# Writing the eight experts of a mixture-of-experts phase out in a row, with their limits loaded into registers ahead

## The chip, the cores and the metric

The kernel runs on one NeuronCore of a Trainium2 chip. The five engines of the core (TensorE, VectorE, ScalarE, GpSimd and SyncE; in the profile PE, DVE, ACT, POOL and SP) each run a program of their own and meet at semaphores. TensorE's weight loads stand in the profile as an engine of their own, PEld. The metric is the device time of one launch in microseconds, as the median of several runs.

## The reference, cut to what matters

The program computes two transformer blocks on x of 4 x 1024 tokens with 256 features. The change touches the mixture of experts of the first block only:

```python
logits = flat_x @ W_router + b_router
top_vals, top_idx = jax.lax.top_k(logits, TOP_K)          # 2 of 8 experts for each of 4096 tokens
...
for e in range(NUM_EXPERTS):                              # 8
    expert_mask = jnp.any(top_idx == e, axis=-1)
    h = jax.nn.relu(flat_x @ W1[e] + b1[e])               # 256 -> 1024
    y = h @ W2[e] + b2[e]                                 # 1024 -> 256
    w = router_weights[:, e] * expert_mask.astype(x.dtype)
    final_output = final_output + y * w[:, None]
```

Ahead of it stand a causal attention and a layer norm; behind it a layer norm, an attention with 8 heads and a gated feed-forward network. None of those is edited.

## The kernel before, in words

`model_program` (L2107) runs the phases one after the other, with a barrier of all engines between them. The attention phase ends with the routing: each token's row is scattered into its two experts' stretches of `slots` in DRAM, and VectorE writes ten small whole numbers into the tile `units` in SBUF (L1028). A **unit** is 256 tokens of one expert. `units[e + 1]` is the number of units that belong to the experts before e, so expert e works on the units g from `units[e + 1]` up to `units[e + 2]`; how many that is depends on the data (here 36 units for the eight experts, four or five each). The heads phase later gathers the results by row.

`moe_phase` (L1042) is the phase of the change. In the profile its tiles carry the letter e: `ex` is the unit's input, `exT_hi` and `exT_lo` its transpose in two parts, `epsH` and `epsY` the sums in PSUM, `eh`, `eh_hi` and `eh_lo` the hidden layer, `ey` the output. Each fp32 operand is split into a rounded part (hi) and a rest (lo), and a product is three matmuls. The weights of an expert stand in one of two buffers, by its parity b: even experts use the tiles called `first_expert`, odd experts `ew_hi` and `ew_lo`.

One unit, engine by engine (`per_unit`):

- SyncE loads `ex` for unit g as soon as TensorE has transposed the unit before (L1154 to L1156).
- TensorE does 48 matmuls into four banks of `epsH` (L1218), transposes the next unit's input (L1203), and does 48 matmuls into `epsY` (L1230).
- ScalarE makes `eh_hi` and `eh` from each of the eight hidden tiles (L1256, L1257) and issues the store of the unit before.
- VectorE subtracts them to `eh_lo` (L1281), then splits the next unit's transpose (L1270, L1272), then adds the bias to `epsY` (L1286).
- GpSimd works per expert, not per unit: when the last unit of expert e - 1 is added up, it splits the weights of the expert after next into hi (CAST, L1174) and lo (TENSOR_TENSOR, L1178) and starts the load of the following ones (`prepare`).

What sets the order is written by hand in `for_units` (L1128), which SyncE, TensorE, ScalarE and VectorE each run. It is a hardware loop over four pairs of experts whose body holds both parities. At each expert the engine loads the upper limit `upto` from `units` into a register; at an even one it loads `before` as well. Then a nest of loops of 16, 8, 4 and 1 with an `If` in each runs the units (one copy of `per_unit` for each parity):

```python
with eng.Fori(0, E // 2) as pair:
    for b in range(2):
        e = 2 * pair + b
        before = upto if b else eng.value_load(units[0:1, bass.ds(e + 1, 1)], ...)
        upto = eng.value_load(units[0:1, bass.ds(e + 2, 1)], ...)
        per_expert(e, b, before, upto)
        ...
        units_from(before, GROUPS)
```

`value_load` becomes a TENSOR_LOAD, register operations and an assertion in the engine's own program, so the engine issues nothing else meanwhile. `per_expert` is a wait: TensorE's for the split weights (`lo_done`, L1207), ScalarE's and VectorE's for the bias. TensorE waits for the first `ex` and transposes it ahead of `for_units` (L1234 to L1237).

Of the kernel before, what the change touches and what calls it, by code (L numbers as in the profile page):

```python
# [1041 lines left out]
def moe_phase(nc, units, first_expert, slots, w_pack, b_pack, results, ident_dram, capacity, most_tokens):  # L1042
# [7 lines left out]
    D = slots.shape[1]  # L1050
    KD = D // P
    E, _, WN = w_pack.shape
    F = WN // (2 * KD)
    KF = F // P
# [4 lines left out]
    GROUPS = (MAX_UNITS, 8, 4, 1)  # L1059
    MOST = results.shape[0] // U - 1  # L1060
    with ExitStack() as ctx:
# [55 lines left out]
        def w1(buf, k, m):  # L1117
            return buf[:, k * F + m * P:k * F + (m + 1) * P]

        def w2(buf, k):  # L1120
            return buf[:, KD * F + k * D:KD * F + (k + 1) * D]

        def wait_alone(eng, semaphore, value):

            eng.wait_ge(semaphore, value)
            eng.sem_inc(unwatched[eng.engine], 1)

        def for_units(eng, per_expert, per_unit):  # L1128


            with eng.Fori(0, E // 2) as pair:
                for b in range(2):
                    e = 2 * pair + b
                    before = upto if b else eng.value_load(units[0:1, bass.ds(e + 1, 1)], min_val=0, max_val=MOST)
                    upto = eng.value_load(units[0:1, bass.ds(e + 2, 1)], min_val=0, max_val=MOST)
                    per_expert(e, b, before, upto)

                    def units_from(first, sizes):


                        with eng.Fori(first, first + sizes[0], sizes[1]) as g:
                            with eng.If(g < upto):
                                if sizes[1] == 1:
                                    per_unit(e, b, g - before, g)
                                else:
                                    units_from(g, sizes[1:])

                    units_from(before, GROUPS)

        @block.sync  # L1150
        def _(sp):
            sp.dma_start(ident[:], ident_dram).then_inc(ident_in, 16)
            def per_unit(e, b, t, g):
                sp.wait_ge(xT_ps, PRIMED + g)  # L1154
                row = nc.s_assert_within(e * capacity + t * U, 0, E * capacity - U, skip_runtime_bounds_check_because="g stays within the units counted")
                sp.dma_start(x[:], slots[bass.ds(row, U), :].rearrange("(n p) d -> p n d", p=P)).then_inc(x_in, 16)  # L1156

            for_units(sp, lambda *_: None, per_unit)
            total = sp.value_load(units[0:1, E + 1:E + 2], min_val=0, max_val=MOST)

            sp.wait_ge(xT_ps, PRIMED + total)
            sp.dma_start(x[:], slots[0:U, :].rearrange("(n p) d -> p n d", p=P)).then_inc(x_in, 16)
            wait_alone(sp, x_in, PRIMED + 16 * total + 16)
# [34 lines left out]
        @block.tensor  # L1198
        def _(pe):
            def transposes():  # L1200
                for k in range(KD):
                    for n in range(NH):
                        last = nc.tensor.transpose(psT[:, k, n * P:(n + 1) * P], x[:, n, k * P:(k + 1) * P], ident[:])  # L1203
                last.then_inc(xT_ps, 1)

            def per_expert(e, b, before, upto):
                wait_alone(pe, lo_done, PRIMED + e)  # L1207

            def per_unit(e, b, t, g):
                pe.wait_ge(xT_done, PRIMED + g + 1)  # L1210
                for m in range(KF):
                    if m < 4:
                        pe.wait_ge(h_done, PRIMED + KF * g)
                    else:
                        pe.wait_ge(h_act, PRIMED + KF * g + m - 3)
                    for k in range(KD):
                        for n, (w, v) in enumerate(((w_hi, xT_hi), (w_hi, xT_lo), (w_lo, xT_hi))):
                            last = nc.tensor.matmul(psH[m % 4][:], w1(w[b], k, m), v[:, k, :], start=(k == 0 and n == 0),  # L1218
                                                    stop=(k == KD - 1 and n == 2))
                    last.then_inc(h_ps, 1)  # L1220

                pe.wait_ge(x_in, PRIMED + 16 * g + 32)
                transposes()
                pe.wait_ge(y_done, PRIMED + NH * g + 1)
                for n in range(NH):
                    for k in range(KF):
                        if n == 0:
                            pe.wait_ge(h_done, PRIMED + KF * g + k + 1)
                        for q, (v, w) in enumerate(((h_hi, w_hi), (h_lo, w_hi), (h_hi, w_lo))):
                            last = nc.tensor.matmul(psY[n][:], v[:, k, n * P:(n + 1) * P], w2(w[b], k),  # L1230
                                                    start=(k == 0 and q == 0), stop=(k == KF - 1 and q == 2))
                last.then_inc(y_ps, 1)

            pe.wait_ge(ident_in, PRIMED + 16)  # L1234
            pe.wait_ge(x_in, PRIMED + 16)
            transposes()
            for_units(pe, per_expert, per_unit)  # L1237

        @block.scalar
        def _(act):  # L1240
            def store(g):

                act.wait_ge(y_done, PRIMED + NH * g + 1)
                act.dma_start(results[bass.ds(nc.s_assert_within(g * U, 0, MOST * U, skip_runtime_bounds_check_because="g stays within the units counted"), U), :].rearrange("(n p) d -> p n d", p=P), y[:]).then_inc(y_out, 16)

            def per_expert(e, b, before, upto):
                wait_alone(act, bias_in[b], 8 * (e - b) + 16)

            def per_unit(e, b, t, g):
                for m in range(KF):  # L1250
                    act.wait_ge(h_ps, PRIMED + KF * g + m + 1)
                    if m == 0:
                        act.wait_ge(y_ps, PRIMED + g)
                    if m >= 4:
                        act.wait_ge(h_done, PRIMED + KF * g + m - 3)
                    nc.scalar.activation(h_hi[:, m], psH[m % 4][:], ACT.Relu, bias=bias[:, b, m:m + 1]).then_inc(h_hi_done, 1)  # L1256
                    nc.scalar.activation(h[:, m % 4], psH[m % 4][:], ACT.Relu, bias=bias[:, b, m:m + 1]).then_inc(h_act, 1)  # L1257
                    if m == 3:
                        store(g)

            for_units(act, per_expert, per_unit)
            total = act.value_load(units[0:1, E + 1:E + 2], min_val=0, max_val=MOST)
            store(total)
            wait_alone(act, y_out, PRIMED + 16 * total + 16)

        @block.vector
        def _(dve):
            def transposed(g):
                dve.wait_ge(xT_ps, PRIMED + g + 1)
                nc.vector.tensor_copy(xT_hi[:], psT[:]).then_inc(xT_hi_done, 1)  # L1270
                dve.wait_ge(xT_hi_done, PRIMED + g + 1)
                nc.vector.tensor_tensor(xT_lo[:], psT[:], xT_hi[:], ALU.subtract).then_inc(xT_done, 1)  # L1272

            def per_expert(e, b, before, upto):
                wait_alone(dve, bias_in[b], 8 * (e - b) + 16)

            def per_unit(e, b, t, g):
                for m in range(KF):
                    dve.wait_ge(h_act, PRIMED + KF * g + m + 1)
                    dve.wait_ge(h_hi_done, PRIMED + KF * g + m + 1)  # L1280
                    nc.vector.tensor_tensor(h_lo[:, m], h[:, m % 4], h_hi[:, m], ALU.subtract).then_inc(h_done, 1)  # L1281
                transposed(g + 1)
                dve.wait_ge(y_ps, PRIMED + g + 1)
                dve.wait_ge(y_out, PRIMED + 16 * g + 16)
                for n in range(NH):
                    nc.vector.tensor_tensor(y[:, n], psY[n][:], bias[:, b, KF:], ALU.add).then_inc(y_done, 1)  # L1286

            nc.vector.memset(y[:], 0.0).then_inc(y_done, 1)
            dve.wait_ge(ident_in, PRIMED + 16)
            transposed(0)  # L1290
            for_units(dve, per_expert, per_unit)


def heads_phase(nc, x1_in, results, route, wkv3, wq, wp, bp_row, ident_dram, mask_dram, maskT_dram, x3_out,
# [915 lines left out]
```

## Time and profile before

| what | value |
|---|---|
| median of 3 runs | 2127.65 us (2125.62 to 2128.72) |
| the profiled execution's own time | 2125.31 us |
| its span, first to last instruction | 2123.6 us |
| mean granted TensorE clock | 0.936 of full speed |
| the phase of the change in the span, from the first transpose to the last unit | 342 to 806 us |
| TensorE busy in that stretch of 464 us | 436.88 us |
| VectorE, ScalarE, GpSimd busy in it | 221.11, 216.21 and 135.10 us |

The page counts as busy only what an engine computes; register, branch and semaphore instructions are sequencer work and appear, when one asks for a line, with a q behind the engine's name (PEldq is TensorE's sequencer). "issue" as the releaser of an idle time says that the engine waited for nothing that the profile shows: its own program was at other instructions. The granted clock is given as a share of full speed: 1.00 is 2.4 GHz, 0.50 is 1.2 GHz.

### The profile page before, as it was taken

The numbers are of one execution on the slowest core, as the hardware profiler recorded it, in microseconds if no ns is written. First come the engines' busy times: TensorE is split into PE (matmuls) and PEld (weight loads), VectorE is DVE, ScalarE is ACT, GpSimd is POOL, SyncE is SP. The second block draws the span as 40 slices with busy tenths as digits, with TensorE's granted clock in tenths as the row PEclk, the third lists the DMA queues.
The fourth block names the chain that finished last, engine by engine and source line by source line (L and its number), as shares of the span: only waits on it lengthen the run. The fifth ranks groups of instructions, "written<-read, shape, count | busy, mean of one in ns | idle before, by whom it ended". The sixth has DMA issues, their size and how long they took to land. (4 is left out here: it accounts for less than half of the span.)

```text
span 2123.6 us, 32486 instructions
## 1 busy us (share of the span) xinstructions
PE 1819.6 (86%) x10886; PEld 1477.6 (70%) x10887; DVE 1079.3 (51%) x2465; ACT 744.0 (35%) x1454; POOL 409.5 (19%) x522
## 2 busy tenths in 40 slices
PE   5888825999999992889999999639999999999996
PEld 4787725999999992555555555427787878878875
DVE  2666542544445445575766665332535536445353
ACT  1323212444444451354454554343312212122121
POOL 0032254331434104212040100010101101011010
PEclk9999957999999996899999999869999999999998
DMA  4112133212222213333243232253000000000000
GB/s 159 54 64 74 51 126 125 82 42 86 82 86 82 79 40 100 94 84 106 68 121 99 62 99 65 59 162 100 10 10 21 11 11 20 10 10 10 11 10 11
DMA packets 80399, 137.83 MB, mean 65 GB/s; under 512 B 10928, under 2 KB 60464, under 8 KB 78640
## 3 DMA queue, kind: packets, MB, share of 16 engines
q1 hardware_dynamic: 60768, 87.95, 14.3%
q0 software_dynamic: 9472, 38.97, 5.6%
q10 hardware_dynamic: 10064, 9.70, 1.3%
q8 instruction: 52, 0.85, 0.2%
q14 instruction: 43, 0.35, 0.1%
HBM read 84.68 MB, written 34.73 MB: 56 GB/s over the span
## 5 line engine op out<-in xcount | busy, mean ns | idle before, releaser
L192 PE MATMUL fmm<-fha,fh 128*128 128x512 f32 x1024 | 244.5, 398 | 12.3 <-ACT fh L287 6.8
L1256 ACT ACTIVATE eh_hi<-epsH,ebias 128x256 fp32r<-128x256 f32 x288 | 147.4, 512 | 288.6 <-PE epsH L1218 282.4
L1783 ACT ACTIVATE mprob<-mST 128x512 f32<-128x512 f32 x288 | 169.0, 597 | 223.1 <-PE mST L1676 148.8
L192 PE MATMUL fmm<-fhb,fh 128*128 128x512 f32 x1024 | 242.1, 396 | 1.7 <-ACT fh L287 1.7
L192 PEld LDWEIGHTS fmm<-fha,fh 128*128 128x128 f32 x1024 | 192.3, 189 | 64.5 <-ACT fh L287 7.3
L1955 DVE TENSOR_REDUCE mnmax<-mS 128x1 f32<-128x1024 f32 (+7 forms) x256 | 182.8, 753 | 98.3 <-PE mS L1649 94.8
L192 PEld LDWEIGHTS fmm<-fhb,fh 128*128 128x128 f32 x1024 | 191.7, 188 | 48.1 <-ACT fh L287 2.2
L327 ACT ACTIVATE fg<-fmm,fscl 128x512 f32<-128x512 f32 x128 | 88.0, 688 | 385.1 <-PE fmm L192 385.1
L1281 DVE TENSOR_TENSOR eh_lo<-eh,eh_hi 128x256 fp32r<-128x256 f32 x288 | 146.0, 513 | 126.7 <-ACT eh L1257 125.6
L277 POOL TENSOR_TENSOR fha<-fg,fha 128x512 fp32r<-128x512 f32 x64 | 82.4, 1287 | 591.4 <-ACT fha L297 591.4
L1672 PE MATMUL mST<-mq_rows,mk_rows 128*128 128x256 f32 (+3 forms) x480 | 157.5, 382 | 16.0 <-DMA mq_rows<-mnmT_lo 13.9
L1257 ACT ACTIVATE eh<-epsH,ebias 128x256 f32<-128x256 f32 x288 | 148.9, 517 | 0.0
L1696 PE MATMUL mO<-mprob,mv 128*64 128x256 f32 (+3 forms) x448 | 146.5, 456 | 0.0
L1692 PE MATMUL mO<-mprob,mv 128*64 128x384 f32 (+3 forms) x512 | 146.5, 420 | 0.0
L1647 PE MATMUL mS<-mk_rows,mq_rows 96*128 96x512 f32 (+3 forms) x384 | 131.2, 400 | 7.2 <-DVE mnmax L1955 3.8
L1672 PEld LDWEIGHTS mST<-mq_rows,mk_rows 128*128 128x128 f32 x480 | 89.1, 198 | 68.7 <-issue 39.3
L192 PE MATMUL fmm<-fxT,fw 128*128 128x512 f32 x512 | 122.3, 398 | 4.5 <-ACT fw L287 4.5
L1218 PE MATMUL epsH<-exT_hi,first_expert 128*128 128x256 f32 x576 | 113.0, 294 | 12.9 <-issue 10.8
L192 PEld LDWEIGHTS fmm<-fxT,fw 128*128 128x128 f32 x512 | 96.2, 189 | 28.3 <-ACT fw L287 4.9
L398 DVE CAST fha<-fg 128x512 fp32r<-128x512 f32 x64 | 27.3, 427 | 163.9 <-ACT fg L327 163.9
L1230 PE MATMUL epsY<-first_expert,eh_hi 128*128 128x256 f32 x576 | 105.8, 283 | 0.0
L1218 PEld LDWEIGHTS epsH<-exT_hi,first_expert 128*128 128x128 f32 x576 | 96.2, 202 | 13.9 <-issue 13.9
(280 smaller groups left out, 3948.9 us busy)
## 6 DMA issues: line engine op xcount, KB each, us to landing
first_expert<-expert_weights_dram POOLq DMA_DIRECT2D x8, 2048.0 KB, 8.4
mchecked<-ffn_weights_dram SPq DMA_DIRECT2D x32, 352.0 KB, 3.1
fstaged<-ffn_weights_dram SPq DMA_DIRECT2D x20, 512.0 KB, 4.0
ex<-slots_dram SPq DMA_DIRECT2D x37, 256.0 KB, 2.7
results_dram<-ey ACTq DMA_DIRECT2D x37, 256.0 KB, 2.1
mq_rows<-mq_hi SPq DMA_DIRECT2D x64, 128.0 KB, 2.4
axs<-xT_dram SPq DMA_DIRECT2D x4, 1024.0 KB, 7.2
axin<-x_dram SPq DMA_DIRECT2D x4, 1024.0 KB, 6.1
```

The source lines that it names most:

```text
L192: last = nc.tensor.matmul(ps, w, rhs[q][:, k, :], start=(k == 0 and q == 0), stop=(k == K - 1 and q == parts - 1))
L1218: last = nc.tensor.matmul(psH[m % 4][:], w1(w[b], k, m), v[:, k, :], start=(k == 0 and n == 0), stop=(k == KD - 1 and n == 2))
L1230: last = nc.tensor.matmul(psY[n][:], v[:, k, n * P:(n + 1) * P], w2(w[b], k), start=(k == 0 and q == 0), stop=(k == KF - 1 and q == 2))
L1256: nc.scalar.activation(h_hi[:, m], psH[m % 4][:], ACT.Relu, bias=bias[:, b, m:m + 1]).then_inc(h_hi_done, 1)
L1257: nc.scalar.activation(h[:, m % 4], psH[m % 4][:], ACT.Relu, bias=bias[:, b, m:m + 1]).then_inc(h_act, 1)
L1281: nc.vector.tensor_tensor(h_lo[:, m], h[:, m % 4], h_hi[:, m], ALU.subtract).then_inc(h_done, 1)
L1647: nc.tensor.matmul(s[:, c:c1], q_rows[n % QB][:3 * HD, tile(PLACE[i])], k_rows[b % 2][:3 * HD, c:c1], start=True, stop=True)
L1672: last = nc.tensor.matmul(s[:, c:c + len(places) * P], k_rows[b % 2][:, tile(t)], q_rows[n % QB][:, places[0] * P:(places[-1] + 1) * P], s ...
L1692: nc.tensor.matmul(O[n % 2][:2 * HD, a:], v1[b % 2][:, t, :], prob[n % 2][:, c:c + width], start=(t == 0), stop=True, skip_group_check=(t ...
L1696: nc.tensor.matmul(O[n % 2][2 * HD:, :width], v1[b % 2][:, t, :], prob[n % 2][:, c:c + width], start=(t == 0), stop=True, skip_group_check ...
L1783: nc.scalar.activation(prob[n % 2][:, m * BANK:(m + 1) * BANK], ST[(NB * n + m) % 2][:], ACT.Exp).then_inc(ex, 1)
L1955: nc.vector.tensor_reduce(nmax[n % 2][:, PLACE[i]:PLACE[i] + 1], s[:, :(i + 1) * P], X, ALU.max, negate=True).then_inc(s_free, 1)
```

## The change

`for_units` loses its hardware loop: a Python loop writes the eight experts out, so each engine's program holds eight copies of the nest and of `per_unit` where it held two. Expert numbers, addresses in `units` and the values waited for in `per_expert` become constants. `limit` loads one number; `all_limits` loads all nine into registers. TensorE does that at the start of its program, ahead of its waits for `ident_in` and `x_in`; VectorE after its `memset`; ScalarE ahead of its first expert. SyncE passes `None` and loads one limit for each expert, as it comes to it. GpSimd's program is not edited.

```diff
-        def for_units(eng, per_expert, per_unit):
-            with eng.Fori(0, E // 2) as pair:
-                for b in range(2):
-                    e = 2 * pair + b
-                    before = upto if b else eng.value_load(units[0:1, bass.ds(e + 1, 1)], min_val=0, max_val=MOST)
-                    upto = eng.value_load(units[0:1, bass.ds(e + 2, 1)], min_val=0, max_val=MOST)
-                    per_expert(e, b, before, upto)
...
+        def limit(eng, e):
+            return eng.value_load(units[0:1, e + 1:e + 2], min_val=0, max_val=MOST)
+
+        def all_limits(eng):
+            return [limit(eng, e) for e in range(E + 1)]
+
+        def for_units(eng, limits, per_expert, per_unit):
+            upto = limits[0] if limits else limit(eng, 0)
+            for e in range(E):
+                b, before = e % 2, upto
+                upto = limits[e + 1] if limits else limit(eng, e + 1)
+                per_expert(e, b, before, upto)
...
-            for_units(sp, lambda *_: None, per_unit)
+            for_units(sp, None, lambda *_: None, per_unit)
...
+            limits = all_limits(pe)
             pe.wait_ge(ident_in, PRIMED + 16)
             pe.wait_ge(x_in, PRIMED + 16)
             transposes()
-            for_units(pe, per_expert, per_unit)
+            for_units(pe, limits, per_expert, per_unit)
...
-            for_units(act, per_expert, per_unit)
+            for_units(act, all_limits(act), per_expert, per_unit)
...
             nc.vector.memset(y[:], 0.0).then_inc(y_done, 1)
+            limits = all_limits(dve)
             dve.wait_ge(ident_in, PRIMED + 16)
             transposed(0)
-            for_units(dve, per_expert, per_unit)
+            for_units(dve, limits, per_expert, per_unit)
```

The nest of loops (`units_from`) stays as it was, one indentation to the left.

How the instructions stand on TensorE. Plain waits and register moves are not listed; ISA rows are register operations and assertions; lines of the changed kernel lie five further down from here on (L1203 is L1208, L1141 is L1146).

The start of TensorE's program in this phase, before:

```order
L1198 UNCONDITIONAL_BRANCH
L1203 MATMUL epsT<-eident,ex 128x128 x4
L1131 UNCONDITIONAL_BRANCH
L1131 ISA
L1134 TENSOR_LOAD units
L1134 ISA x2
L1135 ISA
L1135 TENSOR_LOAD units
L1135 ISA x2
L1141 UNCONDITIONAL_BRANCH
L1142 COMPARE_AND_BRANCH
```

and in the changed kernel (the first two rows of loads stand there nine times; the last of them here):

```order
L1130 TENSOR_LOAD units
L1130 ISA x2
L1208 MATMUL epsT<-eident,ex 128x128 x4
L1146 UNCONDITIONAL_BRANCH
L1147 COMPARE_AND_BRANCH
```

The loads have moved from behind the first transposes to ahead of them, and there are nine.

TensorE from an even expert to the odd one after it, that is from the exit of the inner loops to the entry of the next nest, before:

```order
L1141 COMPARE_AND_BRANCH
L1135 ISA
L1135 TENSOR_LOAD units
L1135 ISA x2
L1141 UNCONDITIONAL_BRANCH
L1142 COMPARE_AND_BRANCH
```

and from an odd expert to the even one after it, before, where the loop over pairs turns (after the last row its head at L1131 and the two loads of L1134 and L1135, shown above, come again):

```order
L1142 UNCONDITIONAL_BRANCH
L1141 ISA
L1141 COMPARE_AND_BRANCH
L1131 REGISTER_ALU
L1131 COMPARE_AND_BRANCH
```

In the changed kernel the place between any two experts reads:

```order
L1147 UNCONDITIONAL_BRANCH
L1146 ISA
L1146 COMPARE_AND_BRANCH
L1146 UNCONDITIONAL_BRANCH
L1147 COMPARE_AND_BRANCH
```

The loads and the loop over pairs are gone from between the experts; the exits and entries of the nest are as they were. TensorE's whole listing grows from 3251 rows to 3934.

## Rows read from the trace of the kernel before

**Rows 1.** The page, part 1: busy time, share and instructions of each engine.

```profile
PE 1819.6 (86%) x10886; PEld 1477.6 (70%) x10887; DVE 1079.3 (51%) x2465; ACT 744.0 (35%) x1454; POOL 409.5 (19%) x522
```

**Rows 2.** Waits, 342 to 806 us: who for whom, us in total, times, longest.

```profile
PE epsT L1203 <- DMA ex<-slots_dram: 49.0, 1, 49.0
PE epsH L1218 <- issue: 21.4, 7, 4.6
...
PE epsH L1218 <- DVE exT_lo L1272: 2.1, 1, 2.1
...
PE epsY L1230 <- DVE eh_lo L1281: 1.7, 2, 0.8
```

**Rows 3.** Timeline of PE: first matmul of experts 1, 2, 3, 4, 6, 7.

```profile
396.21 0.38 PE L1218 MATMUL epsH<-exT_hi,ew_hi 128*128 128x256 f32 x1 [1.94 <-issue]
...
461.24 0.58 PE L1218 MATMUL epsH<-exT_hi,first_expert 128*128 128x256 f32 x1 [4.60 <-issue]
...
525.83 0.38 PE L1218 MATMUL epsH<-exT_hi,ew_hi 128*128 128x256 f32 x1 [3.37 <-issue]
...
576.18 0.57 PE L1218 MATMUL epsH<-exT_hi,first_expert 128*128 128x256 f32 x1 [3.08 <-issue]
...
679.81 0.38 PE L1218 MATMUL epsH<-exT_hi,first_expert 128*128 128x256 f32 x1 [3.10 <-issue]
...
743.32 0.57 PE L1218 MATMUL epsH<-exT_hi,ew_hi 128*128 128x256 f32 x1 [3.37 <-issue]
```

**Rows 4.** Lines L1134, L1135, L1126, L1131: count, ns min/median/max, first and last start.

```profile
L1134 ACTq TENSOR_LOAD <-units x4: 280/284/486, 331.4 to 672.7; - x4
...
L1134 PEldq TENSOR_LOAD <-units x4: 300/302/499, 342.3 to 677.1; - x4
...
L1135 PEldq FUSED_REGOPS  x2: 51/101/151, 394.2 to 394.6; - x2
...
L1126 PEldq EVENT_SEMAPHORE  x1: 51/51/51, 394.9 to 394.9; - x1
...
L1131 PEldq ALU_OP  x1: 36/36/36, 458.0 to 458.0; - x1
...
L1126 PEldq EVENT_SEMAPHORE  x1: 51/51/51, 459.9 to 459.9; - x1
```

**Rows 5.** Windows: length, busy us (count) of PE, PEld, DVE, ACT, POOL; PEclk; DMA.

```profile
350.10:459.20 109.10, 103.49 (x880) 102.26 (x878) 55.03 (x106) 51.75 (x139) 30.36 (x51) 1.00 0.25 83
459.30:466.10 6.80, 4.86 (x22) 4.86 (x23) 1.11 (x2) 2.29 (x6) 6.71 (x18) 0.50 0.07 20
...
575.40:582.10 6.70, 5.92 (x27) 5.93 (x28) 1.81 (x3) 2.91 (x8) 6.61 (x18) 0.50 0.07 20
...
681.20:684.50 3.30, 3.30 (x18) 3.30 (x17) 1.48 (x3) 2.41 (x7) 3.30 (x9) 0.50 0.00 0
...
742.70:749.40 6.70, 6.08 (x28) 6.09 (x29) 1.27 (x3) 3.07 (x8) 0.00 (x0) 0.50 0.00 0
```

**Rows 6.** GpSimd, VectorE's line L1281 and PE in expert 1; L1281 in expert 3.

```profile
403.46 11.28 POOL L1178 TENSOR_TENSOR first_expert<-first_expert 128x256 fp32r<-128x256 f32 x16
...
L1281 DVE TENSOR_TENSOR eh_lo<-eh,eh_hi x16: 411/426/5099, 398.2 to 418.2; 128x256 fp32r<-128x256 f32 x16
...
415.17 0.36 PE L1230 MATMUL epsY<-ew_hi,eh_hi 128*128 128x256 f32 x1 [0.84 <-DVE eh_lo L1281]
...
L1281 DVE TENSOR_TENSOR eh_lo<-eh,eh_hi x16: 414/651/960, 527.8 to 544.6; 128x256 fp32r<-128x256 f32 x16
```

**Rows 7.** Code loads: 343 to 402, 402 to 806, 866 to 1340 us; then line L137.

```profile
q8 instruction: 2, 0.03, 0.2%
...
q14 instruction: 1, 0.01, 0.0%
...
q8 instruction: 22, 0.36, 0.3%
...
L137 PEldq COMPARE_BRANCH  x2: 81/2112/4142, 1399.9 to 2118.8; - x2
```

More of the change, by code:

```diff
@@ L1126, in wait_alone, with units_from @@
             eng.sem_inc(unwatched[eng.engine], 1)
-        def for_units(eng, per_expert, per_unit):
-            with eng.Fori(0, E // 2) as pair:
-                for b in range(2):
-                    e = 2 * pair + b
-                    before = upto if b else eng.value_load(units[0:1, bass.ds(e + 1, 1)], min_val=0, max_val=MOST)
-                    upto = eng.value_load(units[0:1, bass.ds(e + 2, 1)], min_val=0, max_val=MOST)
-                    per_expert(e, b, before, upto)
[L1138 to L1148, printed above, removed]
+        def limit(eng, e):
[8 more added lines that the diff above has]
+                per_expert(e, b, before, upto)
+                def units_from(first, sizes):
+                    with eng.Fori(first, first + sizes[0], sizes[1]) as g:
+                        with eng.If(g < upto):
+                            if sizes[1] == 1:
+                                per_unit(e, b, g - before, g)
+                            else:
+                                units_from(g, sizes[1:])
+                units_from(before, GROUPS)
         @block.sync
```

## The prediction

> **What bounds the kernel now.** Start with the page: TensorE is busy for 86% of the span, VectorE for 51%, ScalarE for 35% [rows 1]. So the question for the phase of the experts, 342 to 806 us, is why TensorE is ever idle there. The waits of that stretch answer it [rows 2]: 49.0 us at its start, until the first `ex` lands; then 21.4 us in seven pieces ahead of `epsH`, ended by "issue"; 2.1 us at the first unit; and 1.7 us in two pieces, ended by VectorE's `eh_lo`. "Issue" means that TensorE waited for nobody: its own program was busy with other instructions. The timeline shows where [rows 3]: at each change of expert. The idle times come in kinds. Two of about 1.9 (expert 1's 1.94, and expert 5's, which is what the sum of 21.4 leaves beside the six shown), two of 3.08 and 3.10 (4 and 6), two of 3.37 (3 and 7), one of 4.60 (2). Odd experts are reached with one load, even ones with two and the turn of the pair loop; and an expert whose last unit ends more levels of the nest pays for more exits.
>
> What fills them is seen by line [rows 4]. Ahead of expert 1 the steps of the load run from 394.2 to the wait for the weights at 394.9; ahead of expert 2 the pair loop and both loads run from 458.0 to 459.9. The rest of each idle time, loop exits and entries, the change leaves alone.
>
> An idle time also has a price behind it [rows 5]. Four stretches have a granted clock of 0.50, which is 1.2 GHz; each begins at or after one of these idle times (those of 4.60, 3.08, 3.10 and the last 3.37), and none follows the 1.94, the other 1.9 or expert 3's 3.37. At full clock 880 matmuls take 103.49 us, 0.118 each; in the first slow stretch 22 take 4.86, 0.221 each. So half of the busy time in a slow stretch is lost: 2.43, 2.96, 1.65 and 3.04 us, together 10.1.
>
> **The change, part by part.** All sums are against the profiled execution, 2125.3 us, which lies 2.3 below the median of the runs.
>
> *Loads between experts, removed.* At each of four odd experts one load with its register steps goes: 394.2 to 394.9 with rounded starts, and expert 2's 1.9 less the 1.23 by which its idle time exceeds expert 3's leaves 0.7; I take 0.75. At each of three even experts both loads and the loop's turn go: 1.95. That is 4 x 0.75 + 3 x 1.95 = 8.9 us, all of it on the path, since TensorE waits for nobody in these gaps. Lower bound: ten load instructions of 0.30 alone, 3.0 us; upper bound 10 us, if each starts up to 0.1 earlier than its rounded row says. I take 8.9, read from first to last instruction.
>
> Each of these loads takes 0.30 us in the rows [rows 4]. The Trainium skill, "DMA: Bandwidth & Descriptors", section "Latency and other measured facts", gives a `tensor_load` a floor of about 600 ns; by that the ten loads alone would be an estimated 6.0 us and the sum some 3 us larger. No run here shows such a floor; the trace decides.
>
> *Nine loads ahead.* On TensorE they stand before the wait for `ex`, inside its 49.0 us of idle time [rows 2]. The engines enter the phase at about 331.4 (ScalarE's first load), and TensorE's first load, right behind the first transpose, stands at 342.3 [rows 4]. Nine at 0.75 take 6.8 us of those 10.9: no cost, with 4 us to spare; without that cover it would be up to 6.8. ScalarE has nothing to do until TensorE's first sums, and VectorE nothing until the transposes: 0. At the first unit the two loads behind the transposes go; there the wait for `exT_lo` remains, so between 0 and 0.5 comes off; I take 0.3.
>
> *SyncE* keeps one load for each expert, a unit ahead of TensorE, so 0. *GpSimd* is not edited and starts each `prepare` when VectorE has added up the last unit, as before.
>
> *The clock.* After the change the idle times are 1.15 to 1.2 (experts 1, 4, 5, 6) and about 2.6 (2, 3, 7). Those of 4 and 6 come below the 1.9 that twice had no fall behind it, so their slow stretches go: 2.96 + 1.65 = 4.6 us. A 2.6 lies between 1.94 (no fall) and 3.08 (fall), and a 3.37 has done both. Of these three, two now fall; I leave it at two, so 0, with bounds of 5.5 gained (none falls) and 2.7 lost (all three fall).
>
> *VectorE against GpSimd.* In the second unit of expert 1 one `eh_lo` takes 5.1 us where the middle one takes 0.43; it ends with GpSimd's stream of subtractions, 403.46 + 11.28 = 414.74, and TensorE goes on at 415.17 after 0.84 of waiting [rows 6]. Expert 5 repeats it: two such waits, 1.7 us [rows 2]. In expert 3 the same meeting costs at most 0.96 for one `eh_lo`, and TensorE does not wait [rows 6]. So it hangs on the moment at which VectorE asks. GpSimd's stream stays where it is and TensorE comes 0.75 earlier; either the moment is now harmless (1.7 gained) or the wait grows by what TensorE gained (2 x 0.75 lost). It did harm at two experts of the six at which GpSimd works, so I take it as gone at one of the two: 0.9, bounds -1.5 and +1.7.
>
> The sum: 8.9 + 0.3 + 4.6 + 0 + 0.9 = 14.7 us. From 2125.3 that is 2110.6, from the median 2113.0; the forecast is **2112**.
>
> **The rivals.**
>
> *VectorE takes it back.* If `eh_lo` is caught at every expert at which GpSimd converts weights (1 to 6), TensorE in the second unit can't pass a point set by GpSimd's stream, and what it has lost by then is the same wherever it started: in expert 1, 1.94 + 0.84 = 2.8 us. Gains are then 0 at experts 1 and 5, 4.60 + 2.4 - 2.8 = 4.2 at 2, 0.6 at 3, 3.2 at 4, 2.0 at 6, and 0.75 at 7 with no conversion beside it: 10.7 with the clock counted. The small waits behind the 0.84 raise the floor by up to a microsecond at each of experts 2, 3, 4 and 6, which leaves 7. I put it at 2118, between 2116.5 and 2121. For it speaks the 5.1; against it expert 3.
>
> *Code has to be fetched on the path*, the case that ends slower. Before, six experts of eight ran on code already used; now all eight are new code. When TensorE jumps over a phase that isn't run, at 2118.8, its branch takes 4.14 us instead of 0.08 [rows 7]. One such wait at each of seven new experts is 29 us, less the 14.7: 2142. It decides if what lies ahead isn't there in time. Against it: the first pass through expert 1's code idled 1.94, the third pass through the same code, expert 5, 1.9; so new code cost no more than old. Between 343 and 402 two pieces of 16 KB came on TensorE's queue q8, between 402 and 806 none (the one piece on q14 is another engine's), so the loop over pairs, whose first turn called for two pieces, kept its code over the next three. In the heads phase, written out in a row, 22 pieces came between 866 and 1340 us, so code is asked for as it is run through [rows 7].
>
> The Trainium skill, "Runtime: NRT & Kernel Launch", section "Instruction fetch mechanics", has the rule behind this rival: a taken branch to code outside a window of two pages makes the engine fetch it first. By it, each turn of the inner loops that spans a page edge would wait too, an estimated 28 more fetches. The trace disagrees for TensorE: a loop that crosses two such edges turned three times with no fetch [rows 7].
>
> *Nothing to speak of.* Another wait could stand behind the loads, for the split weights or `exT_lo`, and end at the same time. The 3.08 and 4.60 are ended by "issue" and not by a semaphore, and what the removed steps fill is seen instruction by instruction; but slow stretches at all three long gaps and two new waits for VectorE would come near it: 2126.
>
> **How the numbers follow.** A measurement of this kernel can tell about 0.2% from no change, 4.3 us; so faster means below 2123.4. Forecast (its own range 2103 to 2116): 0.66. VectorE takes it back: 0.22. Nothing: 0.07. Code on the path: 0.05. The low end is the sum of all upper bounds but the rounding, 8.9 + 0.5 + 10.1 + 1.7 = 21.2 from 2125.3, some 2104, set to 2103 since the small waits of experts 1 and 5 would go too; the high end is that of the second case, 2121. Faster is 0.66 + 0.22 = 0.88, same 0.07, slower 0.05.
>
> **What would show it.** The seven waits of `epsH` for "issue" should shrink from 21.4 to about 12.5 us, in two kinds, 1.2 and 2.6. TensorE's nine loads should stand between 331 and 339, before the first `ex`. No slow stretch should follow the 1.2s. Some seven pieces of code should come on TensorE's queue between 343 and the end of the phase with no idle time at them. An `eh_lo` of several us in the second units would mean the first rival; idle times at changes of expert above 3 us would mean the second; if the 8.9 is wrong, the gaps will say so directly.

## The result and the profile after

The changed kernel takes 2109.71 us (median of 4 runs, 2107.97 to 2115.4) against 2126.91 for the kernel before (4 runs beside it): a ratio of 0.9923, 95% interval 0.9902 to 0.9944. Its profiled execution took 2107.97 us, with a span of 2106.3. All lines of the experts' phase stand five or six further down than before: L1218 is now L1223, L1281 is L1287.

The waits of the phase (342 to 800 us, TensorE's rows), which answer to [rows 2]:

```profile
PE epsH L1223 <- issue: 12.3, 7, 2.6
PE epsH L1223 <- DVE exT_lo L1278: 1.7, 1, 1.7
PE epsY L1235 <- DVE eh_lo L1287: 0.6, 2, 0.3
```

There are still seven idle times that only TensorE's own program explains, but they add up to 12.3 us and not 21.4. The timeline of PE at the first matmuls of experts 1, 2, 3, 6 and 7 shows the two kinds that are left; 4 and 5 are like 1 and 6:

```profile
393.48 0.38 PE L1223 MATMUL epsH<-exT_hi,ew_hi 128*128 128x256 f32 x1 [1.13 <-issue]
...
454.93 0.38 PE L1223 MATMUL epsH<-exT_hi,first_expert 128*128 128x256 f32 x1 [2.61 <-issue]
...
517.86 0.38 PE L1223 MATMUL epsH<-exT_hi,ew_hi 128*128 128x256 f32 x1 [2.61 <-issue]
...
663.70 0.38 PE L1223 MATMUL epsH<-exT_hi,first_expert 128*128 128x256 f32 x1 [1.13 <-issue]
...
725.68 0.38 PE L1223 MATMUL epsH<-exT_hi,ew_hi 128*128 128x256 f32 x1 [2.61 <-issue]
```

The expectations below count from the start of one matmul to the start of the next, which is 0.28 more: 1.4 and 2.9.

Where the nine loads went (line L1130 between 320 and 800 us: instructions, ns min/median/max, first and last start):

```profile
L1130 ACTq TENSOR_LOAD <-units x9: 273/280/480, 328.9 to 333.5; - x9
L1130 DVEq TENSOR_LOAD <-units x9: 298/310/561, 329.0 to 334.2; - x9
L1130 PEldq TENSOR_LOAD <-units x9: 294/307/494, 329.0 to 334.5; - x9
L1130 SPq TENSOR_LOAD <-units x9: 262/274/284, 329.4 to 697.0; - x9
```

On three engines they are over well before the first matmul at 342.75; SyncE still spreads its nine over the phase. The windows, with TensorE's granted clock third from the end:

```profile
342.70:348.00 5.30, 5.25 (x24) 5.26 (x25) 1.44 (x3) 2.51 (x6) 5.21 (x11) 0.50 0.14 46
348.10:518.60 170.50, 163.58 (x1383) 162.10 (x1382) 85.45 (x166) 81.22 (x218) 52.21 (x86) 1.00 0.24 83
518.70:522.00 3.30, 3.30 (x18) 3.30 (x17) 1.12 (x2) 2.20 (x6) 3.30 (x10) 0.50 0.00 0
522.10:726.80 204.70, 198.46 (x1688) 197.23 (x1688) 106.85 (x202) 99.12 (x268) 77.23 (x123) 1.00 0.25 87
726.90:730.20 3.30, 3.30 (x17) 3.30 (x17) 1.20 (x3) 2.39 (x6) 0.00 (x0) 0.50 0.00 0
```

Besides the start of the phase two half-clock stretches are left, behind the 2.61s of experts 3 and 7; before there were four [rows 5]. Behind the 1.13s, and behind expert 2's 2.61, the clock stays at 1.00.

VectorE against GpSimd: nothing like [rows 6] happens in experts 1 and 5 any more, but once in expert 2. Line L1287 from 468 to 480 us, and GpSimd's rows of the timeline there:

```profile
L1287 DVE TENSOR_TENSOR eh_lo<-eh,eh_hi x8: 411/426/4587, 468.6 to 476.4; 128x256 fp32r<-128x256 f32 x8
```

```profile
454.40 6.82 POOL L1179 CAST ew_hi<-first_expert 128x256 fp32r<-128x256 f32 x16
461.31 11.63 POOL L1183 TENSOR_TENSOR ew_lo<-first_expert,ew_hi 128x256 fp32r<-128x256 f32 x16
```

The 4.587 us begin at 468.6 and end just behind GpSimd's row (461.31 + 11.63 = 472.94). Code: the DMA view from 343 to 790 us counts the pieces that TensorE's queue fetched:

```profile
q8 instruction: 7, 0.11, 0.1%
```

Seven pieces, and no idle time beyond the two kinds above, so none of them was waited for.

### The profile page after: what moved, and what is told of

The parts are those of the page before. It is cut to its first block and busy times, and to the rows that moved or that the text cites. A ratio compares the mean times of both kernels' runs of the same rounds, so it can differ in the third digit from the quotient of the medians.

```text
span 2106.3 us, 32354 instructions
## 1 busy us (share of the span) xinstructions
PE 1813.4 (86%) x10886; PEld 1472.2 (70%) x10886; DVE 1081.6 (51%) x2464; ACT 742.7 (35%) x1453; POOL 415.6 (20%) x522
## 5 line engine op out<-in xcount | busy, mean ns | idle before, releaser
L1287 DVE TENSOR_TENSOR eh_lo<-eh,eh_hi 128x256 fp32r<-128x256 f32 x288 | 148.5, 525 | 109.7 <-ACT eh L1263 108.2
L1223 PE MATMUL epsH<-exT_hi,first_expert 128*128 128x256 f32 x576 | 106.8, 284 | 6.5 <-issue 4.9
L398 DVE CAST fhb<-fg 128x512 fp32r<-128x512 f32 x64 | 27.3, 426 | 150.3 <-ACT fg L327 150.3
```

## The experiments

The first question was whether the gain comes from TensorE's own loads. Theory: those loads were on its path, and with the longer idle times went the half-clock stretches behind them. The rivals: it comes from code written out in a row; VectorE's and ScalarE's loads count too; the clock and the meetings with GpSimd are chance. Four kernels ran on one chip, where the kernel before took 2127.91 us (21 runs).

**The change once more.**

> The change once more, beside the three below. Theory (TensorE's own limit loads were on its path, and the short half-clock stretches that followed the longest idle times went with them): 2109.7 us, within 2 us; idle times at the changes of expert again 1.4 from matmul to matmul at experts 1, 4, 5, 6 and 2.9 at 2, 3, 7. Rival (half of the gain is chance, from the moment at which VectorE's subtractions meet GpSimd's and from which idle times the clock falls): 2 to 6 us away from that in some runs, and another set of half-clock stretches.

2112.61 us, ratio 0.9922 (0.9897 to 0.9946), so the gain holds. The idle times are the same seven. The half-clock stretches are not: one, behind expert 3, and no eh_lo over 0.97 us while GpSimd works. The median is 2.9 us from the expected 2109.7, single executions lie between 2108.18 and 2121.81, and the set of stretches is another: so much of the rival came true. The idle times belong to the program; the rest differs from execution to execution.

**TensorE alone has its limits ahead.**

```diff
-            for_units(act, all_limits(act), per_expert, per_unit)
+            for_units(act, None, per_expert, per_unit)
-            limits = all_limits(dve)
-            for_units(dve, limits, per_expert, per_unit)
+            for_units(dve, None, per_expert, per_unit)
```

> Limits in registers ahead on TensorE alone; ScalarE and VectorE load each expert's limit between experts. Theory: those two engines wait for TensorE at each change of expert anyway, so the time is that of the change, 2109.7 within 3 us, and the seven idle times of TensorE stay at 1.4 and 2.9. Rival (VectorE's or ScalarE's loads are on the path too): some 0.7 us at each of seven experts, 5 us more, 2115, seen as waits of TensorE for eh_lo, h_act or exT behind the changes of expert.

2113.25 us, ratio 0.9924 (0.9901 to 0.9948), 0.6 above the change on this chip, and idle times of 12.3 us in seven, as in the change: the loads of ScalarE and VectorE are worth nothing that shows.

**The row of experts alone, no limits ahead.** The last edit on TensorE too:

```diff
-            limits = all_limits(pe)
-            for_units(pe, limits, per_expert, per_unit)
+            for_units(pe, None, per_expert, per_unit)
```

> Eight experts written out in a row on each engine, but no limits ahead: each engine loads one limit at each expert. Theory: each of TensorE's seven idle times is longer than in the change by one load with its register steps, 0.75: 2.15 at experts 1, 4, 5, 6 and 3.65 at 2, 3, 7, together 5.3 more; the clock falls at two or three of the 3.65s and at none of the 2.15s, 0 to 2 us; 2115 to 2117 in all. Rival 1 (what gained is that the program runs straight on with no loop over pairs, and the loads are hidden): 2110, idle times as in the change. Rival 2 (code in a row gives nothing, the loads everything): 2125.

2121.34 us, ratio 0.9962 (0.9943 to 0.9982). TensorE's waits:

```profile
PE epsH L1223 <- issue: 17.1, 7, 3.3
```

That is 4.8 more than the change (5.3 were expected), so of the 9.1 about half is the loop over pairs with its second load, and half the one load that each expert keeps. But the time is 8.7 above the change on this chip, and the expected two to three half-clock stretches became five. One came behind expert 1's idle time of 1.93, another behind expert 5's of 1.79. Expert 1's:

```profile
399.90:403.10 3.20, 3.20 (x17) 3.20 (x17) 1.74 (x3) 2.27 (x7) 3.20 (x9) 0.50 0.05 17
```

So the expectation that nothing follows an idle time of that length was wrong.

**Loads put back.**

```diff
             def per_expert(e, b, before, upto):
+                for _ in range(EXTRA[e]):
+                    limit(pe, e + 1)
                 wait_alone(pe, lo_done, PRIMED + e)
...
+            EXTRA = (0, 1, 0, 0, 2, 3, 4, 0)
             limits = all_limits(pe)
```

> The change, with loads of a limit that nothing uses put back on TensorE alone between experts: one ahead of expert 1, two ahead of 4, three ahead of 5, four ahead of 6. Theory: idle times of 2.1 at expert 1, 2.9 at 4, 3.6 at 5 and 4.4 at 6, together 7 to 7.7 us more than the change; and half-clock stretches come back behind those of 4.4 and 3.6, perhaps behind 2.9, none behind 2.1, each 1.7 to 2.5 us lost: 2120 to 2124. Rival (the half-clock stretches have nothing to do with the length of the idle time): the idle times as above and no new stretch, 2117. Rival (the loads are hidden): 2110.

2122.52 us, ratio 0.9973 (0.9958 to 0.9988): 9.9 above the change on this chip.

```profile
PE epsH L1225 <- issue: 19.1, 7, 3.8
```

The ten loads cost 6.7 us of idle time, 0.67 each (1.81, 2.49, 3.11 and 3.77 at experts 1, 4, 5, 6), and the clock fell behind 2.49, 3.11 and 3.77, not behind 1.81: as the theory had it.

The next four ran together beside the kernel before at 2128.86 us (25 runs): what is left of the idle times, what the loads ahead cost without cover, and what GpSimd costs.

**Nine loads without cover.**

```diff
-            limits = all_limits(pe)
             pe.wait_ge(ident_in, PRIMED + 16)
             pe.wait_ge(x_in, PRIMED + 16)
+            limits = all_limits(pe)
             transposes()
```

> The change, with TensorE's nine loads behind its wait for the first ex, ahead of the first transposes, and not before that wait. Theory: the nine cost nothing in the change since they lie inside that wait; without its cover they are on the path with their 6.1 us (329.0 to 335.1 in the profile after the change), so 6 us above the change, with the first transposes that much behind the landing of ex. Rival (loads of registers overlap other work also elsewhere, or something later in the phase absorbs them): within 2 us of the change.

2115.94 us, ratio 0.9941 (0.9919 to 0.9963), some 4 us above the change's 0.9922, and 6 are within its interval, but so, barely, is the change's own ratio. What decides is the wait at the phase's start:

```profile
PE epsT L1208 <- issue: 55.0, 1, 55.0
```

It is no longer `ex` that ends it, and it is 6.0 longer than the 49.0 of [rows 2]: the cover was real, and so is the price behind it.

**GpSimd quiet**, in the kernel before and in the change.

```diff
-                for n in range(0, WN, PIECE):
+                for n in range(first, WN, PIECE):
...
-                    prepare(e, b)
+                    prepare(e, b, WN - PIECE)
```

> The kernel before, in which GpSimd subtracts only the last 256 columns of an expert's weights from expert 2 on (left out: the rest of the low parts, which keep older values). Theory: the eh_lo of 5.1 us in the second units of experts 1 and 5 is held by GpSimd's stream of subtractions, so no eh_lo takes over 1 us, those two units come from 13.66 to 11.7 or below, and the time is 4 us below the kernel before. Rival (something else holds VectorE there): an eh_lo of several us is still there.

> The same left out of the change. Theory: no eh_lo over 1 us, every second unit at 11.7 or below but for half-clock stretches; 0 to 2 us below the change, as its profiles show between none and 2 us of such waits; so with GpSimd quiet the step from before to after is 12 to 14 us, not 15 to 17. Rival (the meetings with GpSimd cost the change more than these waits show): 4 us or more below the change.

In the kernel before no eh_lo of experts 1 and 5 takes over 0.77 us any more, and their second units take 11.64: the 5.1 us were GpSimd's doing. But the time is 2130.58 us, ratio 1.0004 (0.9984 to 1.0023), and the 4 us are not to be seen in it. In this profile six half-clock stretches follow the idle times, not four, so from TensorE's first sums to its last the phase takes 456.9 us, 2.3 less than the 459.1 of before and not 4. The change, quiet, takes 2108.73 us, ratio 0.9895 (0.9853 to 0.9937), no eh_lo over 0.70 from expert 1 on. From quiet kernel to quiet kernel the step is 21.9 us, where 12 to 14 were expected: none of the change's gain went with GpSimd's subtractions. In these two profiles six stretches stand against one, which may be why the step is larger than the 17.2 of the pair unedited. Whether GpSimd's 2 to 4 us took part in that difference these runs don't settle: it is too little for them.

**A flat loop over the units.**

```diff
-                units_from(before, GROUPS)
+                with eng.If(before < upto):
+                    with eng.Fori(before, upto, 1) as g:
+                        per_unit(e, b, g - before, g)
```

> The change, with the nest of three loops and three branches over the units of an expert written as one branch and one loop from the expert's first unit to its limit, on every engine. Theory: what is left of the seven idle times (1.4 and 2.9 from matmul to matmul) is exits from and entries into the nest, so they come to 0.6 to 0.9 at every expert alike, 8 to 10 us less in all; the clock falls at none of them, another 2 to 4; 8 to 13 us below the change, some 2099 to 2104. Rival 1 (the wait for the split weights, for exT_lo or for code stands behind the exits): idle times of over 1.2 that a semaphore or nothing ends, 0 to 4 us below the change. Rival 2 (a loop whose bounds stand in registers turns more slowly than the nest): more than the 0.12 between the units of one expert, 28 times.

2129.7 us, ratio 0.9999 (0.9978 to 1.0021). No expectation held. Its waits from 342 to 806 us (three rows of them, the second and third TensorE's):

```profile
ACT eh_hi L1255 <- DVE eh_lo L1280: 20.6, 6, 3.5
...
PE epsY L1228 <- DVE eh_lo L1280: 14.2, 25, 1.8
...
PE epsH L1216 <- DVE exT_lo L1271: 1.7, 1, 1.7
```

The "issue" row of epsH is gone: all seven idle times vanished, more than expected. In their place stands VectorE. Line L1280 around the start of expert 1, and GpSimd there:

```profile
L1280 DVE TENSOR_TENSOR eh_lo<-eh,eh_hi x3: 425/953/5549, 395.9 to 402.1; 128x256 fp32r<-128x256 f32 x3
```

```profile
396.37 5.57 POOL L1172 CAST first_expert<-first_expert 128x256 fp32r<-128x256 f32 x16
402.02 12.24 POOL L1176 TENSOR_TENSOR first_expert<-first_expert 128x256 fp32r<-128x256 f32 x16
```

An eh_lo that starts at 396.67, 0.30 behind the start of GpSimd's first conversion, ends behind the last one, 5.55 us later. It is so at all six experts (5.49 to 5.55 us, begun 0.30 to 0.35 behind that start), and behind five of the six a half-clock stretch follows. This is the first rival of the prediction, "VectorE takes it back", in another kernel: without the idle times TensorE, and behind it VectorE, come so early that an eh_lo meets the start of GpSimd's row.

The new theory: it is the unbroken row, and the moment at which an eh_lo meets it, that hold VectorE. Three kernels on one chip, where the kernel before took 2126.92 us (9 runs); in two GpSimd waits for each of its instructions before the next, in one its row begins later.

```diff
+            def alone(ins, e, i):
+                ins.then_inc(step, 1)
+                wait_alone(pool, step, PRIMED + 2 * (WN // PIECE - 1) * (e - 1) + i + 1)
...
                     ins = nc.gpsimd.tensor_copy(w_hi[b][:, n:n + PIECE], stage[:, n:n + PIECE])
+                    if n + PIECE < WN:
+                        alone(ins, e, n // PIECE)
```

(The subtractions likewise.) The other edit, with late = 2 from expert 2 on:

```diff
                 wait_alone(pool, staged, 16 * e)
+                for _ in range(late):
+                    pool.value_load(units[0:1, bass.ds(e, 1)], min_val=0, max_val=MOST)
```

> The flat loops of the run before, and GpSimd waits for the end of each of its 32 conversions and subtractions of an expert before it starts the next. Theory (in the flat kernel the 5.5 us eh_lo at six experts is VectorE held out by GpSimd's unbroken row of conversions; the idle times at the changes of expert are really gone): with an opening after each GpSimd instruction no eh_lo takes over 1.2 us, the units of an expert come to 11.6 to 12 us and their idle times stay at 0.1; the phase takes 426 to 430 us from TensorE's first sums to its last and not 443 as in the change, 13 to 17 us below the change, 2094 to 2100. Rival (VectorE is held for another reason, or GpSimd takes hold again at each start): an eh_lo of over 2 us in each first unit, 2125 to 2131.

> The flat loops, and GpSimd loads a register twice, for nothing, ahead of an expert's first conversion, so that its row begins about 1.3 us later. Theory that the moment decides: in the flat kernel an eh_lo comes 0.30 to 0.34 us behind the start of GpSimd's row every time and is held; 1.3 us later it meets the row in another moment and isn't held there, 2095 to 2112, with or without an eh_lo of some us in the subtractions behind. Rival (whichever eh_lo comes first in the row is held when TensorE doesn't pause between experts): again 5 us at six experts, 2125 to 2131.

> The change, with GpSimd's instructions one by one as in flat_steps. Theory: no eh_lo over 1.2 us, 0 to 2 us below the change, since its profiles lose none to 2 us to such waits; GpSimd's longer row is hidden, as it has over 48 us for each expert. Rival (the openings cost VectorE or GpSimd more than they save): at or above the change, with TensorE waiting for eh_lo at more experts or for the split weights.

flat_steps takes 2091.08 us, ratio 0.9830 (0.9797 to 0.9864), 36 us below the kernel before and below the expected 2094 to 2100; the phase takes 424.2 us where 426 to 430 were expected. Its eh_lo around the start of expert 1, and its windows:

```profile
L1289 DVE TENSOR_TENSOR eh_lo<-eh,eh_hi x9: 424/426/606, 394.2 to 406.0; 128x256 fp32r<-128x256 f32 x9
```

```profile
343.90:348.70 4.80, 4.80 (x22) 4.80 (x23) 0.85 (x2) 2.23 (x6) 3.47 (x9) 0.50 0.16 55
348.80:768.10 419.30, 418.29 (x3578) 417.07 (x3578) 220.68 (x428) 212.17 (x571) 134.97 (x223) 1.00 0.24 82
```

No eh_lo of the phase is over 1.0 us; TensorE is busy for 418.29 of 419.30 us, at full clock throughout. At all six experts an eh_lo still starts 0.29 to 0.35 us behind the row's start, as in flat, and takes 0.43: at the same moment in the row, the openings make the difference.

flat_late takes 2097.15 us, ratio 0.9854 (0.9822 to 0.9886), 30 us below the kernel before, with no eh_lo over 0.97: begun later, GpSimd's unbroken row held nobody for long. The theory's reason does not hold, though. The eh_lo and the row at the start of expert 2:

```profile
453.54 0.43 DVE L1282 TENSOR_TENSOR eh_lo<-eh,eh_hi 128x256 fp32r<-128x256 f32 x1 [0.31 <-ACT eh L1258]
454.26 0.43 DVE L1282 TENSOR_TENSOR eh_lo<-eh,eh_hi 128x256 fp32r<-128x256 f32 x1 [0.30 <-ACT eh L1258]
```

```profile
452.65 0.54 POOL L1169 DMA_DIRECT2D ebias<-expert_biases_dram  x1 [35.70 <-DVE ey L1287]
453.93 6.90 POOL L1174 CAST ew_hi<-first_expert 128x256 fp32r<-128x256 f32 x16 [0.74 <-issue]
```

The row begins some 0.75 us later against TensorE's first matmul of the expert (3.0 us behind it, 2.25 in flat), not the expected 1.3, and that is about the distance from one eh_lo to the next (454.26 less 453.54). So the next eh_lo stands where the held one stood, 0.23 to 0.33 behind the row's start at the six experts, and takes 0.42 to 0.45; here it is GpSimd's second conversion that gives way, with 0.60 to 0.68 us in place of 0.41. At 0.30 and 0.31 us flat's eh_lo is held and flat_late's isn't, so the moment in the row alone doesn't decide. What GpSimd did just before its row is another difference, since in flat it issued a transfer up to the row's start and here it loaded registers; no run tests that one.

In the change itself, openings are worth little: after_steps takes 2108.0 us, ratio 0.9920 (0.9891 to 0.9949), as its theory expected.

**Loads between experts again, in the flat kernel.** The flat kernels left a question: why did the 0.7 us that the flat loop still has between experts cost nothing?

```diff
-            limits = all_limits(pe)
-            for_units(pe, limits, per_expert, per_unit)
+            for_units(pe, None, per_expert, per_unit)
```

(ScalarE and VectorE likewise, on flat_steps.)

> flat_steps with the limits loaded between experts again on TensorE, ScalarE and VectorE, one load for each expert, as before the first look ahead. The trace of flat_steps shows TensorE's program at the change to expert 2 done from 449.5 to 450.2 us while its last matmul of expert 1 starts at 451.5: it runs some 2 us ahead of the matmuls. Theory: one load with its steps, 0.65 to 0.75, fits into that lead together with the 0.75 of the flat loops, so TensorE's idle times stay at 0.1 and the time is that of flat_steps, 2091 within 3 us: without the nest, loading ahead is worth nothing. Rival (a load waits for the matmuls ahead of it, or costs its 0.75 anyway): idle times of 0.5 to 0.9 at seven changes of expert, 4 to 6 us above flat_steps, 2095 to 2097.

2094.69 us, ratio 0.9847 (0.9821 to 0.9873), its interval overlapping that of flat_steps; by the ratios it is 3.6 us slower, which lies between the theory and the rival. The traces decide: the phase takes 423.3 us, 0.9 less than in flat_steps. Its waits have no "issue" row for epsH, and the load is there all the same:

```profile
L1131 PEldq TENSOR_LOAD <-units x1: 309/309/309, 391.8 to 391.8; - x1
...
L1131 PEldq SEQ_ASSERT  x1: 26/26/26, 392.4 to 392.4; - x1
```

All steps of the change to expert 1 are over at 392.9, and the last matmul of expert 0 starts at 393.53. The load is hidden by matmuls that TensorE's program issued before it.

## Why the prediction was right, and where it missed

The forecast of 2112 lay 2.3 us from the measured median, which is inside its own narrower range. By its steps, each against the profiled executions:

*Loads between experts, 8.9.* The seven idle times went from 21.4 to 12.3 us: 9.1, with 0.76 to 0.81 at each odd expert (0.75 forecast) and 1.95 to 1.99 at each even one (1.95). Shown by unroll_only and extra_loads, and by tensor_only to be TensorE's loads alone. TensorE's nine loads take 0.294 to 0.494 here, 0.307 in the middle. That is below the floor of about 600 ns that the Trainium skill's "DMA: Bandwidth & Descriptors", section "Latency and other measured facts", gives a `tensor_load`; the measurement decides.

*Nine loads ahead, 0.* Their last start is 334.5, the first matmul's 342.75, and uncovered shows the 6 us that the wait hides.

*First unit, 0.3.* The wait for exT_lo went from 2.1 to 1.7.

*The clock, 4.6: mis-sized.* By the prediction's reckoning, half of the busy time in two stretches of 3.30 is 3.3 lost, against 10.1 before, so the clock gave 6.8. The units show a little less: an expert's first unit takes 11.73 us where no stretch follows the idle time, and the first units of experts 2, 4, 6 and 7 were together 9.1 longer before, those of 3 and 7 together 2.8 after. So it gave 6.4, and "half of the busy time" overstates the loss by a tenth to a fifth. The stretches at experts 4 and 6 went as forecast. The step that missed is "two still fall, so 0": two of the three 2.6s did fall, but for 3.3 us each where expert 2's and 7's stretches before were 6.8 and 6.7 long. Its reading that an idle time of 1.9 has nothing behind it came from two cases and is no rule (the table below).

*VectorE against GpSimd, 0.9: mis-sized.* The second units of experts 1 and 5 took 13.66 us before where an undisturbed one takes 11.64, 4.0 in all. After, experts 2 and 6 lose 1.5 and 0.6. That gave 1.9, above the step's upper bound of 1.7: the bound counted only the two waits of 0.84 and not the smaller gaps behind them. "Gone at one of the two" isn't what happened either: the wait went at both, and another came at expert 2. In after_again no second unit loses over 0.1, so there the step gave 4.0. It had the direction, and the size is chance.

Two effects are in no step. Expert 0's first unit took 0.2 us longer; it began 2.5 us sooner, while the clock stood at 0.50. And short units (last section) saved 1.1 less over all experts. From its first sums to its last TensorE took 443.2 us after and 459.1 before: 15.9 less, where the terms (9.1, 6.4, 1.9, less 0.2 and 1.1) make 16.1. The two profiled executions are 17.3 apart: TensorE's first sums also began 2.5 us sooner, of which 0.4 is the first unit's and the rest an earlier end of the phase before, and the part behind took 1.1 longer. So how near the forecast came is in part luck. Only the 9.1 and the 0.4 come from what the program does each time. VectorE's 1.9 would be 4.0 with after_again's profile, the clock's 6.4 would be 7.6 with that of after_steps (one stretch, 1.5 lost), and 1.0 of the 17.3 lies outside the phase.

*The rivals.* Code was not waited for: seven pieces came, with no idle time at the changes of expert beyond the program's own steps. Whether a jump there left the pages already fetched, the trace doesn't show. The Trainium skill's "Runtime: NRT & Kernel Launch", section "Instruction fetch mechanics", has a taken branch out of a window of two pages wait for its page; it is the loop over pairs of the kernel before, which turned three times with no fetch [rows 7], that disagrees with it for TensorE. "VectorE takes it back" did not come, with 1.13 and 2.61 us of idle time left. The kernel flat shows that it was a true danger: with these gone too it took back the change's gain and what the flat loop had won besides.

The prediction put the loads down as wholly on the path because TensorE waits for nobody there. That holds for a deeper reason, which it did not see. TensorE's program runs ahead of its matmuls. The steps of the loops at the change to expert 2 (line L1146 from 450 to 454.9 us) and the last matmul of expert 1 in the timeline of the change:

```profile
L1146 PEldq FUSED_REGOPS  x7: 37/37/37, 450.1 to 453.4; - x7
L1146 PEldq COMPARE_BRANCH  x7: 69/203/209, 450.2 to 453.5; - x7
```

```profile
452.04 0.28 PE L1235 MATMUL epsY<-ew_lo,eh_hi 128*128 128x256 f32 x1
```

The exits begin 2.0 us before that matmul starts, and 2.2 before it ends; the whole change of expert takes the program from 450.1 to 454.9, 4.8 us. What is over the lead is idle time, 4.8 less 2.2, the 2.61 of the timeline. So the nest's exits and entries had used up the lead, and each load stood behind it in full. In flat_loads the same load fits into the lead and costs nothing.

## What to carry to other kernels

Cost the program of an engine between two stretches of its work as a whole, against the lead with which it runs ahead: only what exceeds the lead is idle time, so the same load is worth all of its time in one kernel and nothing in another. Before taking an idle time away, ask what it keeps apart: here, without the idle times, GpSimd's row held a subtraction of VectorE at six experts of six, and only with openings in that row, or with the row begun later, did the kernel come out 36 or 30 us below the one before instead of level with it. Where a loss follows some idle times and not others, two cases of none are no evidence; look at it over several executions.

## What the runs showed of the hardware

*A lead of 2.0 us.* In the change and in flat_steps TensorE's first loop step at the change to expert 2 lies 2.0 us before the start of expert 1's last matmul (450.1 and 452.04; 449.5 and 451.5). In the kernel before it is the same there (454.4 and 456.37).

*VectorE held by a row of GpSimd instructions.* A subtraction of 0.43 us took 4.6 to 5.55 us at some meetings with an unbroken row, until that row ended. At the others it took up to 1.1. The Trainium skill, "SBUF — State Buffer", section "SBUF: two separate sides", has a VectorE instruction with two inputs in SBUF contend with a GpSimd instruction that reads SBUF, the loser blocked for the whole of the other's instruction. The meetings up to 1.1 agree, a GpSimd subtraction taking 0.7 to 0.9; the held ones don't, as VectorE waited there for the whole row of sixteen conversions, which start 0.35 apart. The moment alone did not separate the held from the others: 0.30 to 0.35 behind the row's start VectorE is held at six experts of six in flat, and at 0.23 to 0.33 at none in flat_late. What decides stays open.

*The clock behind idle times.* Over the ten profiles of this study with the nest, from the rows of the granted clock behind the changes of expert:

| idle time of TensorE, us | changes of expert | with a half-clock stretch behind |
|---|---|---|
| 1.1 to 1.2 | 24 | 0 |
| 1.8 to 1.9 | 9 | 3 |
| 2.5 to 2.6 | 22 | 12 |
| 3.1 to 3.4 | 12 | 11 |
| 3.8 to 4.6 | 3 | 3 |

So a longer idle time makes the fall likelier, and which one falls is not the program's alone: expert 3's 2.61 fell in the change, in after_again and not in tensor_only.

*Short units.* Some units run faster than others at the same granted clock, among them those behind a unit in which TensorE had waited briefly for VectorE: in the kernel before the windows of the third to the fifth unit of expert 1, each with a unit's 96 matmuls and the transposes, take 11.24, 11.42 and 11.63 us:

```profile
421.85:433.09 11.24, 11.24 (x102) 11.24 (x101) 5.45 (x12) 5.94 (x16) 0.00 (x0) 1.00 0.24 76
433.20:444.62 11.42, 11.42 (x102) 11.42 (x101) 5.45 (x12) 5.94 (x16) 0.00 (x0) 1.00 0.15 47
444.74:456.37 11.63, 11.63 (x102) 11.63 (x100) 5.45 (x12) 5.94 (x16) 0.00 (x0) 1.00 0.13 45
```

Against 11.64 that is 0.6 us for the three, where the unit with the wait lost 2.0. Short units stand elsewhere too, as in expert 2 of quiet_before (11.44 and 11.42), where TensorE waits for no eh_lo. What makes them is not settled by these runs.
